# A recurrent scan of three columns per lane becomes one of four, and the held state is prepared without the gate

## The chip, the cores and the metric

The kernel runs on one core of a Trainium2 chip. The metric is the device time of one execution in microseconds, the median of several runs. Below, TensorE is PE, VectorE is DVE, ScalarE is ACT, GpSimd is POOL and SyncE is SP.

## The reference

The input `x` is (16, 32, 32, 128) in float32. It is normalised over its last dimension. From the grey image (the mean over channels) come gradient scores and a small MLP, which decides for each image whether its 1,024 tokens are read row by row or column by column. The sequence then goes through an input projection and a bidirectional GRU with 128 hidden units, and an output projection is added to `x`:

```python
def step(h, xt):
    gh = h @ whh.T + bhh
    xr, xz, xn = jnp.split(xt, 3, axis=-1)
    hr, hz, hn = jnp.split(gh, 3, axis=-1)
    r = jax.nn.sigmoid(xr + hr)
    z = jax.nn.sigmoid(xz + hz)
    n = jnp.tanh(xn + r * hn)
    h_new = (1.0 - z) * n + z * h
    return (h_new, h_new)
...
y = jnp.concatenate([yf, yb], axis=-1) @ out_w.T + out_b
return x + y.reshape(Bx, Hx, Wx, C)
```

The 1,024 steps of a direction depend on each other. The two directions are independent.

## The kernel before

The first 118 us normalise, transpose and score the images and prepare the weights: `whh` is scaled and split into float16 parts (`wsplit`) on GpSimd. After that comes the recurrence, written out in full, with no loop on the chip: 1,024 steps `r`, in each of which direction 0 (forward) and direction 1 (backward) make one step each. Hidden units lie on the 128 partitions and the 16 images of the batch along the free dimension. The order on each engine is written by hand, and semaphores join the engines.

In a step, PE (`step`) makes nine small float16 matmuls for one direction, three each for the reset gate, the candidate's hidden part and the update gate, in this order. They read `halves`, the new state split in two float16 parts. All matmuls of the recurrence are recorded on line 590. Between the two directions PE fills the bias of the next block of eight steps, and behind them one float32 matmul of that block's input gates (`fill_input`) or of the output projection (`project`, which reads the states of a block from `state`).

ACT makes for each direction the reset sigmoid (line 488, into `rpair`), the update sigmoid of the negated argument, 1 - z (line 491, into `gain`), and the tanh of the candidate (line 494, into `drive`).

DVE makes four small operations for each direction and step:

- `candidate` (line 881): a `tensor_tensor_scan` over 16 lanes of 2 columns, from `rpair` and PSUM to PSUM. It computes xn + r * hn. It waits for the reset sigmoid and, with a second wait on line 880, for the matmuls.
- `hold_state` (line 908): a `scalar_tensor_tensor` of 16 columns that computes (gain - 1) * old state into the middle column of `drive`. It waits for the update sigmoid.
- `new_state` (line 892): a `tensor_tensor_scan` over 16 lanes of 3 columns (48 columns). With the columns (0, 1 - z, 1) of `gain` and (-n, -z * h, -BIG) of `drive`, the middle result is the new state and the last is that state plus BIG, which rounds it. It waits for one semaphore, `drive_ready`, which both `hold_state` and the tanh raise.
- `split_state` (line 901): from the last two results it makes `halves`, of 32 columns.

A scan runs over all its columns in one instruction, each column's result being the last result times the first operand plus (or minus) the second. The order of DVE in step r, which the prediction follows, is candidate 0, hold 0, new state 0, candidate 1, split 0, hold 1, new state 1, split 1. In two of eight steps `add_output` (line 872, 128 columns) stands between hold 0 and new state 0, and in the first 16 steps a `select` of 960 columns (line 856).

Of the kernel before, what the change touches and what calls it, by code (L numbers as in the profile page):

```python
# [32 lines left out]
JA = 2  # L33
BIG = 1.5 * 2.0 ** 12
TINY = 3.0 * 2.0 ** -24
NORM_MIN = 2.0 ** 5
# [64 lines left out]
def build(nc, x, gamma, beta, w1t, b1, w2t, b2, in_w, in_b, wiht, whht, bih, bhh, outwt, out_b, consts, out):  # L101
# [35 lines left out]
    norm = sb("norm", [P, 2])  # L137
    scale = sb("scale", [P, 2])
    sk = sb("sk", [P, 1])
# [24 lines left out]
    lg = sb("lg", [B, 16])  # L164
    diag = sb("diag", [B, B], F16)
    ones16 = sb("ones16", [B, P], F16)
    mask = sb("mask", [P, B], I32)

    state = sb("state", [P, 2, RING + 1, 3 * B])
    drive = sb("drive", [P, 2, 3 * COLS])  # L170
    halves = sb("halves", [P, 2, 2, 2, B], F16)
    rpair = sb("rpair", [P, 2, 2 * COLS])
    gain = sb("gain", [P, 2, 3 * COLS])

# [27 lines left out]
    cast_set = sem("cast_set")  # L202
    eps_set = sem("eps_set")
    weights_set = sem("weights_set")
# [22 lines left out]
    update_ready = [sem(f"update_ready{d}") for d in range(2)]  # L227
    cand_pre = [sem(f"cand_pre{d}") for d in range(2)]
    state_ready = [sem(f"state_ready{d}") for d in range(2)]
    halves_ready = [sem(f"halves_ready{d}") for d in range(2)]  # L230
    drive_ready = [sem(f"drive_ready{d}") for d in range(2)]
    square_set = sem("square_set")
# [23 lines left out]
    def place(s, d):  # L256

        return s if d == 0 else TB - 1 - s

    def state_of(r, d):  # L260

        return state[:, d, r // TB * TB + place(r % TB, d), :].rearrange("p (n k) -> p n k", k=3)

    def thirds_of(t, e, d):

        return t[:, e, 3 * B * d:3 * B * (d + 1)].rearrange("p (n k) -> p n k", k=3)

# [69 lines left out]

    N_INIT = 11

    @block.gpsimd  # L340
    def _(g):

        g.memset(rpair[:, :, :], 0.0).then_inc(init_done, 1)
        for e in range(2):
            thirds = gain[:, e, :].rearrange("p (n k) -> p n k", k=3)
            g.memset(thirds[:, :, 0], 0.0).then_inc(init_done, 1)
            g.memset(thirds[:, :, 2], 1.0).then_inc(init_done, 1)
            thirds = drive[:, e, :].rearrange("p (n k) -> p n k", k=3)
            g.memset(thirds[:, :, 1], 0.0).then_inc(init_done, 1)
            g.memset(thirds[:, :, 2], -BIG).then_inc(init_done, 1)  # L350
        g.memset(halves[:, :, :, :, :], 0.0).then_inc(init_done, 1)
# [45 lines left out]
        link(g.tensor_scalar(w_all, w_all, sk[:, 0:1], None, ALU.mult))  # L397
        link(g.tensor_copy(parts[0], w_all))
# [5 lines left out]
    def _(act):  # L404
# [36 lines left out]

        act.wait_ge(eps_set, 1)
        act.activation(table[:, :], eps[:, :], ACT.Sqrt)
# [37 lines left out]
        def body(base, inverse, negative):  # L481
            for r in range(RING):
                q, s, e = r // TB, r % TB, r % 2
                turn = base + (r + 1)
                for d in range(2):
                    at = place(s, d) * COLS + d * B
                    act.wait_ge(reset_pre[d], turn)
                    act.activation(rpair[:, e, 2 * B * d:2 * B * (d + 1)].rearrange("p (n k) -> p n k", k=2)[:, :, 1],  # L488
                                   R[q][:, at:at + B], ACT.Sigmoid, scale=inverse).then_inc(reset_ready[d], 1)
                    act.wait_ge(update_pre[d], turn)  # L490
                    act.activation(thirds_of(gain, e, d)[:, :, 1],  # L491
                                   Z[q][:, at:at + B], ACT.Sigmoid, scale=negative).then_inc(update_ready[d], 1)
                    act.wait_ge(cand_pre[d], turn)
                    act.activation(thirds_of(drive, e, d)[:, :, 0],  # L494
                                   cand[:, (2 * e + d) * 2 * B:(2 * e + d + 1) * 2 * B].rearrange("p (n k) -> p n k", k=2)[:, :, 1],
                                   ACT.Tanh, scale=negative).then_inc(drive_ready[d], 1)

# [6 lines left out]
        with act.If(is_usual == 1):  # L504
            recurrence(NORM_MIN / TOP, -NORM_MIN / TOP)
        with act.Else():
# [4 lines left out]
    def _(pe):  # L511
# [111 lines left out]
        def project(q, d):  # L623

            h = state[:, d, q * TB:(q + 1) * TB, :].rearrange("p s (b k) -> p (s b) k", k=3)[:, :, 1]
            return mm(Y[:, d * C:(d + 1) * C], h, outw[:, d, :], start=(d == 0))
# [82 lines left out]
    def _(dve):  # L709
# [138 lines left out]
        link(v.tensor_tensor(lg[:, 7:8], lg[:, 7:8], lg[:, 4:5], ALU.mult))  # L848
        v.tensor_scalar(diag[:, :], con[0:B, C_IDENT:C_IDENT + B], lg[:, 7:8], TINY, ALU.mult, ALU.mult).then_inc(diag_set, 1)
        dve.wait_ge(mask_mm, 1)  # L850
        link(v.tensor_scalar(mask[:, :], bank[7][:, 0:B], TINY, None, ALU.is_equal))
        dve.wait_ge(seq_set, 2 * B)
# [32 lines left out]
        def new_state(base, r, d):  # L885
            e, cols = r % 2, slice(3 * B * d, 3 * B * (d + 1))
            ring = r // TB * TB + place(r % TB, d)
            turn = base + (r + 1)
            dve.wait_ge(drive_ready[d], 2 * turn - 1)
            if turn == 1:  # L890
                dve.wait_ge(update_ready[d], turn)
            v.tensor_tensor_scan(state[:, d, ring, :], gain[:, e, cols], drive[:, e, cols], 0.0,  # L892
                                 ALU.mult, ALU.subtract).then_inc(state_ready[d], 1)

        def split_state(base, r, d):
            e = r % 2
# [4 lines left out]
            v.scalar_tensor_tensor(out=halves[:, e, d, :, :], in0=new[:, :, 2].unsqueeze(1).to_broadcast([P, 2, B]),  # L901
                                   scalar=-BIG, in1=both, op0=ALU.add, op1=ALU.subtract).then_inc(halves_ready[d], 1)
# [74 lines left out]
```

## Time and profile before

| quantity | value |
|---|---|
| median of 3 runs | 1757.04 us (1756.46 to 1758.0) |
| time of the profiled execution | 1756.46 us |
| its span from first to last instruction | 1754.6 us |
| PE busy | 1626.4 us, 93% |
| DVE busy | 1497.8 us, 85% |
| ACT busy | 1204.6 us, 69% |
| POOL busy | 57.3 us, 3% |
| granted PE clock in the recurrence | 0.50 |

The median of the runs is 0.6 us above the profiled execution. Ends of matmuls are modelled, so that a busy PE need not be the bound. Starts of an instruction are to be read against the starts and ends of others: where one begins some 0.03 us after another engine's result, it was waiting for it.

### The profile page before, as it was taken

The numbers are of one execution on the slowest core, as the hardware profiler recorded it, in microseconds if no ns is written. First come the engines' busy times: TensorE is split into PE (matmuls) and PEld (weight loads), VectorE is DVE, ScalarE is ACT, GpSimd is POOL, SyncE is SP. The second block draws the span as 40 slices with busy tenths as digits, with TensorE's granted clock in tenths as the row PEclk, the third lists the DMA queues.
The fourth block names the chain that finished last, engine by engine and source line by source line (L and its number), as shares of the span: only waits on it lengthen the run. The fifth ranks groups of instructions, "written<-read, shape, count | busy, mean of one in ns | idle before, by whom it ended". The sixth has DMA issues, their size and how long they took to land.

```text
span 1754.6 us, 63588 instructions
## 1 busy us (share of the span) xinstructions
PE 1626.4 (93%) x21570; PEld 1286.7 (73%) x21570; DVE 1497.8 (85%) x9055; ACT 1204.6 (69%) x6271; POOL 57.3 (3%) x126
## 2 busy tenths in 40 slices
PE   3548999999999999999999999999999999999997
PEld 2425777777777777777777777777777777777776
DVE  7879888888888888888888888888888888888887
ACT  7935666666666666666666666666666666666666
POOL 5520000000000000000000000000000000000000
PEclk9655555555555555555555555555555555555555
DMA  5200000000000000000000000000000000000000
GB/s 165 73 7 8 12 14 11 15 11 14 12 15 11 13 13 12 13 12 15 11 15 7 13 13 13 11 14 12 14 11 15 11 14 11 13 13 13 13 13 16
DMA packets 40118, 31.17 MB, mean 18 GB/s; under 512 B 3448, under 2 KB 37624, under 8 KB 39800
## 3 DMA queue, kind: packets, MB, share of 16 engines
q1 hardware_dynamic: 39800, 27.13, 5.3%
q8 instruction: 176, 2.88, 0.7%
q14 instruction: 142, 1.16, 0.2%
HBM read 18.73 MB, written 8.39 MB: 15 GB/s over the span
## 4 chain that ended last, share of the span: by engine, by line
PE 74%; DVE 11%; ACT 10%; issue 4%; DMA 0%; POOL 0%; SPq 0%; ACTq 0%; DVEq 0%; POOLq 0%
PE bank L590 73%; DVE bank L881 5%; ACT rpair L488 3%; ACT drive L494 3%; DVE state L892 3%; DVE halves L901 2%; ACT big L430 1%; ACT seq L426 1%; ACT xin L414 0%; DMA gamma_row<-in_gamma 0%; DVE seq L856 0%; PE bank L524 0%; POOL xin L359 0%; DVE drive L908 0%; PE bank L537 0%
## 5 line engine op out<-in xcount | busy, mean ns | idle before, releaser
L590 PEld LDWEIGHTS bank<-halves,wsplit 128*128 128x128 f16 x18432 | 730.2, 107 | 359.6 <-DVE halves L901 267.5
L590 PE MATMUL bank<-halves,wsplit 128*128 128x16 f16 x18432 | 917.4, 183 | 53.8 <-DVE halves L901 45.7
L892 DVE TENSOR_TENSOR_SCAN state<-gain,drive 128x48 f32<-128x48 f32 x2048 | 527.4, 258 | 180.3 <-ACT drive L494 6.1
L590 PE MATMUL bank<-seq,wcomb 128*128 128x128 f32 x1536 | 593.0, 491 | 0.2 <-DVE seq L856 0.2
L494 ACT ACTIVATE drive<-bank 128x16 f32<-128x16 f32 x2048 | 394.6, 193 | 237.3 <-DVE bank L881 34.5
L488 ACT ACTIVATE rpair<-bank 128x16 f32<-128x16 f32 x2048 | 378.1, 185 | 243.8 <-PE bank L590 243.8
L881 DVE TENSOR_TENSOR_SCAN bank<-rpair,bank 128x32 f32<-128x32 f32 x2048 | 462.4, 226 | 11.1 <-issue 7.7
L901 DVE SCALAR_TENSOR_TENSOR halves<-state 128x32 f16<-128x32 f32 x2048 | 399.1, 195 | 35.5
L491 ACT ACTIVATE gain<-bank 128x16 f32<-128x16 f32 x2048 | 392.9, 192 | 36.7
L590 PEld LDWEIGHTS bank<-seq,wcomb 128*128 128x128 f32 x1536 | 385.9, 312 | 0.7 <-DVE seq L856 0.7
L908 DVE SCALAR_TENSOR_TENSOR drive<-gain,state 128x16 f32<-128x16 f32 x2046 | 365.0, 178 | 1.6
L590 PE MATMUL bank<-ind,bias 6*128 6x128 bf16 (+1 forms) x768 | 297.9, 389 | 0.0
L590 PE MATMUL bank<-outw,state 128*128 128x128 f32 x512 | 197.9, 491 | 0.9 <-DVE state L892 0.9
L590 PEld LDWEIGHTS bank<-outw,state 128*128 128x128 f32 x512 | 128.7, 310 | 1.0 <-DVE state L892 1.0
L590 PEld LDWEIGHTS bank<-ind,bias 6*128 6x128 bf16 x768 | 75.5, 98 | 18.1
L524 PE MATMUL bank<-con,xin 128*128 128x128 f32 x128 | 29.7, 409 | 50.2 <-POOL xin L359 50.2
L872 DVE TENSOR_TENSOR big<-bank,big 128x128 f32<-128x128 f32 x256 | 72.3, 283 | 1.7 <-PE bank L590 1.3
L524 PEld LDWEIGHTS bank<-con,xin 128*128 128x128 f32 x128 | 23.8, 214 | 55.4 <-issue 35.0
L359 POOL TENSOR_SCALAR xin<-xin,rstd,shift 128x128 f32<-128x128 f32 x96 | 45.6, 495 | 36.9 <-DVE shift L743 28.6
L426 ACT ACTIVATE seq<-bank,gb 128x512 f32<-128x512 f32 (+1 forms) x32 | 41.8, 1307 | 0.0
L430 ACT ACTIVATE big<-bank,gb 128x512 f32<-128x512 f32 (+1 forms) x32 | 41.3, 1292 | 0.0
L590 PE MATMUL bank<-obias,ones 3*128 3x128 bf16 x128 | 36.2, 282 | 0.0
(114 smaller groups left out, 203.8 us busy)
## 6 DMA issues: line engine op xcount, KB each, us to landing
xin<-in_x SPq DMA_DIRECT2D x16, 512.0 KB, 3.6
big<-in_x SPq DMA_DIRECT2D x128, 64.0 KB
out<-big SPq DMA_DIRECT2D x128, 64.0 KB
wih<-in_wiht SPq DMA_DIRECT2D x2, 384.0 KB
con<-in_consts SPq DMA_DIRECT2D x1, 424.0 KB, 5.0
whh<-in_whht SPq DMA_DIRECT2D x2, 192.0 KB
inw<-in_in_w SPq DMA_DIRECT2D x1, 128.0 KB
outw<-in_outwt SPq DMA_DIRECT2D x2, 64.0 KB
```

The costliest lines, as they stand in the source:

```text
L426: act.activation(dst.rearrange("c j p b -> c j (p b)"), src[:, :].rearrange("c (j p) -> c j p", j=4), ACT.Identity, bias=gb[:, 1:2], scale ...
L430: act.activation(dst, src[:, :].rearrange("c (j h m) -> c j h m", j=4, m=WD // TPP), ACT.Identity, bias=gb[:, 1:2], scale=gb[:, 0:1]).then ...
L488: act.activation(rpair[:, e, 2 * B * d:2 * B * (d + 1)].rearrange("p (n k) -> p n k", k=2)[:, :, 1], R[q][:, at:at + B], ACT.Sigmoid, scal ...
L491: act.activation(thirds_of(gain, e, d)[:, :, 1], Z[q][:, at:at + B], ACT.Sigmoid, scale=negative).then_inc(update_ready[d], 1)
L494: act.activation(thirds_of(drive, e, d)[:, :, 0], cand[:, (2 * e + d) * 2 * B:(2 * e + d + 1) * 2 * B].rearrange("p (n k) -> p n k", k=2)[ ...
L524: ins = nc.tensor.transpose(bank[2 * (q % 2) + half][:, j * P:(j + 1) * P], xin[:, q, 4 * half + j, :], identity)
L590: return nc.tensor.matmul(o, w, m, start=start, stop=True, skip_group_check=True)
L872: v.tensor_tensor(t, Y[:, d * C:(d + 1) * C], t, ALU.add).then_inc(y_used, 1)
L881: v.tensor_tensor_scan(cand[:, (2 * e + d) * 2 * B:(2 * e + d + 1) * 2 * B], rpair[:, e, 2 * B * d:2 * B * (d + 1)], NX[q][:, at:at + 2 * ...
L892: v.tensor_tensor_scan(state[:, d, ring, :], gain[:, e, cols], drive[:, e, cols], 0.0, ALU.mult, ALU.subtract).then_inc(state_ready[d], 1)
L901: v.scalar_tensor_tensor(out=halves[:, e, d, :, :], in0=new[:, :, 2].unsqueeze(1).to_broadcast([P, 2, B]), scalar=-BIG, in1=both, op0=ALU. ...
L908: v.scalar_tensor_tensor(out=thirds_of(drive, e, d)[:, :, 1], in0=thirds_of(gain, e, d)[:, :, 1], scalar=-1.0, in1=old[:, :, 1], op0=ALU.a ...
```

## The change

The new-state scan gets four columns per lane instead of three, 64 instead of 48. Its first operand, `zquad`, has the columns (0, K, 1 - z, 1) and its second, `rec`, has (n, -K h, K h, BIG K), with K = 2 to the 12th. The four results are n, K (n - h), K h + (1 - z) K (n - h) = K times the new state, and that plus BIG K. The states are so held K times as large. The weights `whh`, the scales of the activations and `outw` take up the factor.

`hold_state` goes. In its place `record_state`, a `tensor_tensor` of 32 columns, writes the pair (-K h, K h) of the new state into `rec` for the next step. It needs no gate. It stands right behind `split_state` for direction 0, and behind the next step's candidate 0 for direction 1. `new_state` now names three waits: `cand_ready` (tanh), `update_ready` and `rec_ready`, where it had one.

```diff
-            e, cols = r % 2, slice(3 * B * d, 3 * B * (d + 1))
+            e, cols = r % 2, slice(4 * B * d, 4 * B * (d + 1))
...
-            dve.wait_ge(drive_ready[d], 2 * turn - 1)
-            if turn == 1:
-                dve.wait_ge(update_ready[d], turn)
-            v.tensor_tensor_scan(state[:, d, ring, :], gain[:, e, cols], drive[:, e, cols], 0.0,
-                                 ALU.mult, ALU.subtract).then_inc(state_ready[d], 1)
+            dve.wait_ge(cand_ready[d], turn)
+            dve.wait_ge(update_ready[d], turn)
+            if not (isinstance(base, int) and base + r == 0):
+                dve.wait_ge(rec_ready[d], base + r)
+            v.tensor_tensor_scan(state[:, d, ring, :], zquad[:, e, cols], rec[:, e, cols], 0.0,
+                                 ALU.mult, ALU.add).then_inc(state_ready[d], 1)
...
-            both = state[:, d, slot::RING - slot, 1::3]
+            both = state[:, d, slot::RING - slot, 2::4]
...
-        def hold_state(base, r, d):
+        def record_state(r, d):
             e = r % 2
-            old = state_of((r - 1) % RING, d)
-            dve.wait_ge(update_ready[d], base + (r + 1))
-            v.scalar_tensor_tensor(out=thirds_of(drive, e, d)[:, :, 1], in0=thirds_of(gain, e, d)[:, :, 1], scalar=-1.0,
-                                   in1=old[:, :, 1], op0=ALU.add, op1=ALU.mult).then_inc(drive_ready[d], 1)
+            new = state_of(r, d)
+            v.tensor_tensor(rec[:, 1 - e, 4 * B * d:4 * B * (d + 1)].rearrange("p (n k) -> p n k", k=4)[:, :, 1:3],
+                            new[:, :, 2:3].to_broadcast([P, B, 2]),
+                            signs[:, 0:2 * B].rearrange("p (n k) -> p n k", k=2), ALU.mult).then_inc(rec_ready[d], 1)
...
                 candidate(base, r, 0)
-                if base + r > 0:
-                    hold_state(base, r, 0)
+                if not (first and r == 0):
+                    record_state((r - 1) % RING, 1)
...
                 candidate(base, r, 1)
                 split_state(base, r, 0)
-                if base + r > 0:
-                    hold_state(base, r, 1)
+                record_state(r, 0)
                 new_state(base, r, 1)
```

Ahead of the recurrence, GpSimd gets four more memsets and one multiplication of `outw` (256 columns) by 1 / K, and DVE one more operation on a [128, 1] column in place of a memset. The matmul that spreads the choice of direction over the partitions has float32 operands instead of float16:

```diff
+        link(g.tensor_scalar(outw[:, :, :], outw[:, :, :], 1.0 / K, None, ALU.mult))
...
+        v.tensor_scalar(scale[:, 2:3], sk[:, :], 1.0 / K, None, ALU.mult)
...
-        nc.tensor.matmul(bank[7][:, 0:B], ones16[:, :], diag[:, :], start=True, stop=True).then_inc(mask_mm, 1)
+        nc.tensor.matmul(bank[7][:, 0:B], con[0:B, C_ONES:C_ONES + P], diag[:, :], start=True, stop=True).then_inc(mask_mm, 1)
```

## Rows read from the trace of the kernel before

**Rows 1.** The page, part 1: busy time of each engine.

```profile
PE 1626.4 (93%) x21570; PEld 1286.7 (73%) x21570; DVE 1497.8 (85%) x9055; ACT 1204.6 (69%) x6271; POOL 57.3 (3%) x126
```


**Rows 2.** Timeline of one step: start us, length us, engine, line, operation.

```profile
1005.21 0.26 DVE L892 TENSOR_TENSOR_SCAN state<-gain,drive 128x48 f32<-128x48 f32 x1
...
1005.39 0.23 DVE L881 TENSOR_TENSOR_SCAN bank<-rpair,bank 128x32 f32<-128x32 f32 x1
1005.52 0.18 DVE L901 SCALAR_TENSOR_TENSOR halves<-state 128x32 f16<-128x32 f32 x1
1005.63 0.17 DVE L908 SCALAR_TENSOR_TENSOR drive<-gain,state 128x16 f32<-128x16 f32 x1
...
1005.76 0.42 PE L590 MATMUL bank<-halves,wsplit 128*128 128x16 f16 x9
1005.87 0.26 DVE L892 TENSOR_TENSOR_SCAN state<-gain,drive 128x48 f32<-128x48 f32 x1
1006.07 0.18 ACT L488 ACTIVATE rpair<-bank 128x16 f32<-128x16 f32 x1 [0.23 <-PE bank L590]
...
1006.17 0.20 DVE L901 SCALAR_TENSOR_TENSOR halves<-state 128x32 f16<-128x32 f32 x1
...
1006.29 0.23 DVE L881 TENSOR_TENSOR_SCAN bank<-rpair,bank 128x32 f32<-128x32 f32 x1
...
1006.77 0.26 DVE L892 TENSOR_TENSOR_SCAN state<-gain,drive 128x48 f32<-128x48 f32 x1
```


**Rows 3.** Timeline at 945 and 1003 us: candidate scans whose operands were ready.

```profile
945.06 0.18 ACT L488 ACTIVATE rpair<-bank 128x16 f32<-128x16 f32 x1
...
945.20 0.26 DVE L892 TENSOR_TENSOR_SCAN state<-gain,drive 128x48 f32<-128x48 f32 x1 [0.18 <-ACT drive L494]
...
945.38 0.22 DVE L881 TENSOR_TENSOR_SCAN bank<-rpair,bank 128x32 f32<-128x32 f32 x1
...
1002.79 0.18 ACT L488 ACTIVATE rpair<-bank 128x16 f32<-128x16 f32 x1 [0.23 <-PE bank L590]
...
1003.05 0.20 DVE L901 SCALAR_TENSOR_TENSOR halves<-state 128x32 f16<-128x32 f32 x1
1003.17 0.22 DVE L881 TENSOR_TENSOR_SCAN bank<-rpair,bank 128x32 f32<-128x32 f32 x1
```


**Rows 4.** Groups by line: busy us, mean ns of one | idle before.

```profile
L892 DVE TENSOR_TENSOR_SCAN state<-gain,drive 128x48 f32<-128x48 f32 x2048 | 527.4, 258 | 180.3 <-ACT drive L494 6.1
L881 DVE TENSOR_TENSOR_SCAN bank<-rpair,bank 128x32 f32<-128x32 f32 x2048 | 462.4, 226 | 11.1 <-issue 7.7 <-ACT rpair L488 3.4
L901 DVE SCALAR_TENSOR_TENSOR halves<-state 128x32 f16<-128x32 f32 x2048 | 399.1, 195 | 35.5
L494 ACT ACTIVATE drive<-bank 128x16 f32<-128x16 f32 x2048 | 394.6, 193 | 237.3 <-DVE bank L881 34.5
...
L488 ACT ACTIVATE rpair<-bank 128x16 f32<-128x16 f32 x2048 | 378.1, 185 | 243.8 <-PE bank L590 243.8
L908 DVE SCALAR_TENSOR_TENSOR drive<-gain,state 128x16 f32<-128x16 f32 x2046 | 365.0, 178 | 1.6
```


**Rows 5.** Timeline of VectorE at five moments: whole steps and stalls.

```profile
388.09 0.26 DVE L892 TENSOR_TENSOR_SCAN state<-gain,drive 128x48 f32<-128x48 f32 x1 [0.16 <-ACT drive L494]
...
441.33 0.26 DVE L892 TENSOR_TENSOR_SCAN state<-gain,drive 128x48 f32<-128x48 f32 x1
...
771.85 0.23 DVE L881 TENSOR_TENSOR_SCAN bank<-rpair,bank 128x32 f32<-128x32 f32 x1 [0.26 <-issue]
...
790.99 0.23 DVE L881 TENSOR_TENSOR_SCAN bank<-rpair,bank 128x32 f32<-128x32 f32 x1 [0.26 <-issue]
...
1748.63 0.26 DVE L892 TENSOR_TENSOR_SCAN state<-gain,drive 128x48 f32<-128x48 f32 x1
```


**Rows 6.** Source line 880, a separate wait instruction of VectorE.

```profile
L880 DVEq EVENT_SEMAPHORE  x2048: 21/21/131, 118.9 to 1748.7; - x187
```


**Rows 7.** Timeline before the recurrence: the last GpSimd work on the weights.

```profile
104.10 2.08 POOL L400 TENSOR_TENSOR wsplit<-whh,wsplit 128x768 f16<-128x768 f32 x1
```

More of the change, by code:

```diff
@@ L33 @@
 JA = 2
-BIG = 1.5 * 2.0 ** 12
-TINY = 3.0 * 2.0 ** -24
+K = 2.0 ** 12
+BIG = 1.5 * 2.0 ** 12 * K
 NORM_MIN = 2.0 ** 5
@@ L137, in build @@
     norm = sb("norm", [P, 2])
-    scale = sb("scale", [P, 2])
+    scale = sb("scale", [P, 3])
     sk = sb("sk", [P, 1])
@@ L164, in build @@
     lg = sb("lg", [B, 16])
-    diag = sb("diag", [B, B], F16)
-    ones16 = sb("ones16", [B, P], F16)
+    diag = sb("diag", [B, B])
     mask = sb("mask", [P, B], I32)
-    state = sb("state", [P, 2, RING + 1, 3 * B])
-    drive = sb("drive", [P, 2, 3 * COLS])
+    state = sb("state", [P, 2, RING + 1, 4 * B])
+    rec = sb("rec", [P, 2, 4 * COLS])
+    signs = sb("signs", [P, 2 * COLS])
     halves = sb("halves", [P, 2, 2, 2, B], F16)
     rpair = sb("rpair", [P, 2, 2 * COLS])
-    gain = sb("gain", [P, 2, 3 * COLS])
+    zquad = sb("zquad", [P, 2, 4 * COLS])
     bank = [ctx.enter_context(nc.psum_tensor(f"bank{i}", [P, 512], F32)) for i in range(8)]
@@ L228, in build @@
     cand_pre = [sem(f"cand_pre{d}") for d in range(2)]
+    cand_ready = [sem(f"cand_ready{d}") for d in range(2)]
     state_ready = [sem(f"state_ready{d}") for d in range(2)]
     halves_ready = [sem(f"halves_ready{d}") for d in range(2)]
-    drive_ready = [sem(f"drive_ready{d}") for d in range(2)]
+    rec_ready = [sem(f"rec_ready{d}") for d in range(2)]
     square_set = sem("square_set")
@@ L260, in state_of @@
     def state_of(r, d):
-        return state[:, d, r // TB * TB + place(r % TB, d), :].rearrange("p (n k) -> p n k", k=3)
-    def thirds_of(t, e, d):
-        return t[:, e, 3 * B * d:3 * B * (d + 1)].rearrange("p (n k) -> p n k", k=3)
+        return state[:, d, r // TB * TB + place(r % TB, d), :].rearrange("p (n k) -> p n k", k=4)
     block = ctx.enter_context(nc.Block())
@@ L336, in _ @@
         sp.wait_ge(out_done, 16 * NBLK)
-    N_INIT = 11
+    N_INIT = 15
     @block.gpsimd
@@ L344, in _ @@
         for e in range(2):
[L345 to L350, printed above, removed]
+            quad = zquad[:, e, :].rearrange("p (n k) -> p n k", k=4)
+            g.memset(quad[:, :, 0], 0.0).then_inc(init_done, 1)
+            g.memset(quad[:, :, 1], K).then_inc(init_done, 1)
+            g.memset(quad[:, :, 3], 1.0).then_inc(init_done, 1)
+            rows = rec[:, e, :].rearrange("p (n k) -> p n k", k=4)
+            g.memset(rows[:, :, 1:3], 0.0).then_inc(init_done, 1)
+            g.memset(rows[:, :, 3], BIG).then_inc(init_done, 1)
+        pairs = signs[:, :].rearrange("p (n k) -> p n k", k=2)
+        g.memset(pairs[:, :, 0], -1.0).then_inc(init_done, 1)
+        g.memset(pairs[:, :, 1], 1.0).then_inc(init_done, 1)
         g.memset(halves[:, :, :, :, :], 0.0).then_inc(init_done, 1)
@@ L396, in _ @@
         g.wait_ge(square_set, 1)
-        link(g.tensor_scalar(w_all, w_all, sk[:, 0:1], None, ALU.mult))
+        link(g.tensor_scalar(w_all, w_all, scale[:, 2:3], None, ALU.mult))
         link(g.tensor_copy(parts[0], w_all))
@@ L440, in image @@
                 evacuate(rnd, q, (1,))
-        act.wait_ge(eps_set, 1)
+        act.wait_ge(cast_set, 1)
         act.activation(table[:, :], eps[:, :], ACT.Sqrt)
@@ L490, in body @@
                     act.wait_ge(update_pre[d], turn)
-                    act.activation(thirds_of(gain, e, d)[:, :, 1],
+                    act.activation(zquad[:, e, 4 * B * d:4 * B * (d + 1)].rearrange("p (n k) -> p n k", k=4)[:, :, 2],
                                    Z[q][:, at:at + B], ACT.Sigmoid, scale=negative).then_inc(update_ready[d], 1)
                     act.wait_ge(cand_pre[d], turn)
-                    act.activation(thirds_of(drive, e, d)[:, :, 0],
+                    act.activation(rec[:, e, 4 * B * d:4 * B * (d + 1)].rearrange("p (n k) -> p n k", k=4)[:, :, 0],
                                    cand[:, (2 * e + d) * 2 * B:(2 * e + d + 1) * 2 * B].rearrange("p (n k) -> p n k", k=2)[:, :, 1],
-                                   ACT.Tanh, scale=negative).then_inc(drive_ready[d], 1)
+                                   ACT.Tanh, scale=inverse).then_inc(cand_ready[d], 1)
         def recurrence(inverse, negative):
@@ L504, in _ @@
         with act.If(is_usual == 1):
-            recurrence(NORM_MIN / TOP, -NORM_MIN / TOP)
+            recurrence(NORM_MIN / (TOP * K), -NORM_MIN / (TOP * K))
         with act.Else():
@@ L623, in project @@
         def project(q, d):
-            h = state[:, d, q * TB:(q + 1) * TB, :].rearrange("p s (b k) -> p (s b) k", k=3)[:, :, 1]
+            h = state[:, d, q * TB:(q + 1) * TB, :].rearrange("p s (b k) -> p (s b) k", k=4)[:, :, 2]
             return mm(Y[:, d * C:(d + 1) * C], h, outw[:, d, :], start=(d == 0))
@@ L848, in _ @@
         link(v.tensor_tensor(lg[:, 7:8], lg[:, 7:8], lg[:, 4:5], ALU.mult))
-        v.tensor_scalar(diag[:, :], con[0:B, C_IDENT:C_IDENT + B], lg[:, 7:8], TINY, ALU.mult, ALU.mult).then_inc(diag_set, 1)
+        v.tensor_scalar(diag[:, :], con[0:B, C_IDENT:C_IDENT + B], lg[:, 7:8], None, ALU.mult).then_inc(diag_set, 1)
         dve.wait_ge(mask_mm, 1)
-        link(v.tensor_scalar(mask[:, :], bank[7][:, 0:B], TINY, None, ALU.is_equal))
+        link(v.tensor_copy(mask[:, :], bank[7][:, 0:B]))
         dve.wait_ge(seq_set, 2 * B)
```

10 lines of the change are left out of this document (4 added, 6 removed).

## The prediction, made before the change was run

> **What bounds the kernel now.** I read the page's busy times first, then the timeline of single steps, then the groups by line. PE is busy 93% and DVE 85% of the span [rows 1], so neither share says what sets a step. The timeline does. Two closed loops of waits run through a step, and both take 1.56 us [rows 2].
>
> Loop A is direction 0's own recurrence. New state 0 starts at 1005.21; split 0 at 1005.52, just behind its end; PE's matmuls at 1005.76; the reset sigmoid at 1006.07; candidate 0 at 1006.29; the next new state 0 at 1006.77. Each begins 0.02 to 0.06 us after what it needs, so nothing in it has slack: 1.56 us.
>
> Loop B goes through the other direction, by the order of DVE. New state 0 at 1005.21, candidate 1 at 1005.39, new state 1 at 1005.87, split 1 at 1006.17, candidate 0 at 1006.29, new state 0 at 1006.77. That is 0.18 + 0.48 + 0.30 + 0.12 + 0.48 = 1.56 us [rows 2]. The reader is to see that 0.18 and 0.12 are no waits for data. At 945 us the reset sigmoid had ended at 945.24, and the candidate scan still began only at 945.38, 0.18 behind the start of the 48-column scan before it. At 1003 us it had ended at 1002.97, and the candidate began at 1003.17, 0.12 behind the start of the split [rows 3]. So I take 0.18 as the time for which a 48-column scan keeps the next scan out, and 0.12 as that of a 32-column split.
>
> The regular step averages (441.33 - 388.09) / 34 = 1.566 us over steps 161 to 195, where new state 0 stands at those times [rows 5]. Not every step is regular. At 771.85 and 790.99, twelve steps apart, candidate 1 comes 0.26 us late with nothing to wait for; 12 x 1.566 is 18.79, the rows are 19.14 apart, so the stall cost 0.35. DVE issues 10.5 instructions a step (eight operations, two separate waits, half an output addition or its wait), so 12.2 steps are 128 instructions, and I take one such stall for every 128. From step 161 to step 1023 there are 862 steps in 1748.63 - 388.09 = 1360.54 us, of which 862 x 1.566 = 1349.89 are regular. The 10.65 left over, by 862 / 12.2 = 71 stalls, are 0.15 us a stall.
>
> **The scan.** Sixteen more columns. Their price isn't in the trace for this form, so I bound it. From a 32-column split to a 16-column hold it is 195 - 178 = 17 ns for 16 columns. From the 32-column candidate scan to the 48-column state scan it is 258 - 226 = 32 ns, though the first has its operands in PSUM [rows 4]. I take 33, since it is the same operation, and keep 17 as the low end. The Trainium skill (DVE: opcode table, instruction layouts, handler registers and perf-mode slots; 6. Datapath and trigger behaviour) says that this scan feeds each result back and so runs at half throughput; by it the 32 is the columns' own price, and the 17 would belong to other operations only.
>
> This price is paid in a different number of places by each loop. Loop A has one new-state scan in full: 1.566 + 0.033 = 1.599 us. Loop B has it twice. New state 1 ends 0.033 later, and so does split 1. And new state 0 keeps candidate 1 out for 0.18 + 0.033, if the time for which a scan holds the next one grows as its length does. That makes 1.56 + 0.066 = 1.626. I take off 0.004, because a candidate that stands straight behind another operation is the shorter by up to 0.01 (0.22 at 945.38 against 0.23) [rows 3]. So loop B sets the step: 1.622, which is 0.056 more than now, and over 1,023 steps 57.3 us. In the first 15 a long select replaces part of the waits, and hold no longer delays it; I leave 0.4 us of their 0.8 out: 56.9 us.
>
> **Hold against record.** Each costs DVE one operation. The record has 32 columns, so it is like the split: 195 ns in place of 178, and 0.12 instead of 0.11 before the next may start. It hides in the wait for tanh. Split 0 starts at 1005.52 and new state 1 at 1005.87 [rows 2]; 0.11 and 0.12 leave 0.12 us free. With an output addition in front of new state 0 the room is nearly gone, and 0.01 to 0.02 missing in 256 steps would be 4 us; I charge nothing and keep it for the range. What hold's wait for the update gate gives back is nothing in a regular step: hold 1 ended at 1005.80 and new state 1 started at 1005.87, behind the tanh.
>
> **The waits.** Where two waits are named, one stays on the operation and the second is an instruction of 21 ns of its own, 2,048 of them for line 880 [rows 6]; its gate is passed early. The change gives `new_state` two more named waits. The first named, `cand_ready`, is the late one and should stay on the scan. Update gate and record are done by then, so the separate wait is passed while tanh runs: no charge, at worst 2 x 0.021 a step. It is two more instructions per step, 12.5 in all, so 128 of them are 10.2 steps instead of 12.2: 100 stalls instead of 84, 16 x 0.15 = 2.4 us.
>
> **Pitches.** `rec` and `zquad` are written at a pitch of 16 bytes, where it was 12. The reset sigmoid writes at 8 bytes in 185 ns, the tanh at 12 bytes in 193 [rows 4]. Another 8 ns on each tanh would be 2 x 0.008 x 1,023 = 16 us in loop B; the low end is nothing. The two rows are of different functions, so I take nothing, and put the 16 in the range. The Trainium skill (SBUF — State Buffer; Door 1: The DMA port swizzle) speaks against the change here: an access that crosses to a new 16-byte line pays a penalty, and at the new pitch each column has a line of its own. The same rule calls a pitch of four float32 values free; by the one half of it the sum is 16 us higher, by the other as it stands.
>
> **Ahead of the recurrence.** The multiplication of `outw` is hidden: GpSimd ends its weights at 106.2 us [rows 7], and the recurrence starts at about 118, behind DVE's scores. One 256-column operation against 2.08 us for 768 is 0.7 us. Uncovered it would cost that. The memsets lie in GpSimd's idle start. For the float32 mask matmul and one small DVE operation I estimate 0.3 us on the path.
>
> **Sum.** 56.9 + 2.4 + 0.3 = 59.6 us on the profiled execution's 1756.46 is 1816.1, and the median of the runs is 0.6 above it: 1816.7, predicted 1817. With the pitches' 16, or with the candidates' 0.004 and the record's 4 us, it reaches 1832; down to 1806 if the hold time grows by 0.023 instead of 0.033.
>
> **The rivals.** (1) Loop A alone counts, because the next scan is let in at the same 0.18 after a longer scan. Then loop B is 1.56 + 0.033 and A sets the step: 0.033 x 1,023 = 33.8, with 2.7 of the small terms 1793.5. For it: 0.18 may be a fixed time; against: 0.12 behind the 32-column split shows that it depends on what stands in front. (2) A column costs 17 / 16 ns: loop B 1.594, 0.028 x 1,023 = 28.6, so 1788. Against it is the scans' own 32 ns. (3) The new waits fall on the path: 43 us more, 1860, if the late wait becomes the separate instruction. Rows show the early one there. (4) Faster: `hold_state`'s release, not the tanh, is what starts new state now, and added columns are free. It decides once the scan's length adds less per step than the hold gave up. The largest prize is all the stalls, 84 x 0.15 = 12.6: 1744, and the scan would have to add under 0.012 a step. Against it: hold ends 0.07 before new state 1 starts [rows 2]. (5) PE is the bound and hides the scan: 1757 + 2.7 = 1760. PE's 93% speaks for it; that its matmuls start 0.06 behind the split's end (1005.70 to 1005.76) against.
>
> **How the numbers follow.** The forecast, 1806 to 1832, gets 0.60; rival 1 0.13; rival 2 0.09; rival 3 and a mishap beyond 1832 of pitch and record together 0.12; rival 4 0.03; rival 5 0.03. The range goes from 1788, which takes in both cheap cases, to 1834: over 8 in 10. Within 0.2% (3.5 us) is what a measurement can't tell from no change. Rival 4 makes faster 0.03, rival 5 is at that edge and makes same 0.03, all else is slower, 0.94.
>
> **What would show it.** The state scan at 0.29 us; candidate 1 starting 0.21 behind new state 0; candidate 0 starting 0.12 behind split 1, with its reset sigmoid long done; steps of 1.62 us; late instructions every 10.2 steps. Steps of 1.60, with candidate 0 right behind its sigmoid, would be rival 1. The prediction is wrong if DVE's hold times don't follow the columns, or if PE or ACT turns out longer at the new pitch.

## The result and the profile after

The changed kernel takes 1811.9 us (median of four runs, 1810.38 to 1812.55), the kernel before 1756.99 us: 1.0321 times as long, with a 95% interval of 1.0305 to 1.0338. It is slower by 55 us, as forecast (1817, between 1788 and 1834). The profiled execution of the changed kernel is a little above the median: 1813.18 us, span 1811.4.

The page's busy times, part 1, of the changed kernel, against [rows 1]:

```profile
PE 1675.6 (93%) x21571; PEld 1283.2 (71%) x21571; DVE 1562.2 (86%) x9056; ACT 1228.2 (68%) x6271; POOL 58.5 (3%) x131
```

PE's share is the same 93% and DVE's went from 85% to 86%, so the shares show nothing of where 55 us went. The timeline of one step does. It is the changed kernel's answer to [rows 2], with ACT's reset sigmoid of direction 0:

```profile
1008.96 0.29 DVE L895 TENSOR_TENSOR_SCAN state<-zquad,rec 128x64 f32<-128x64 f32 x1
...
1009.17 0.20 DVE L883 TENSOR_TENSOR_SCAN bank<-rpair,bank 128x32 f32<-128x32 f32 x1
1009.29 0.21 DVE L904 SCALAR_TENSOR_TENSOR halves<-state 128x32 f16<-128x32 f32 x1
...
1009.64 0.29 DVE L895 TENSOR_TENSOR_SCAN state<-zquad,rec 128x64 f32<-128x64 f32 x1
1009.84 0.19 ACT L490 ACTIVATE rpair<-bank 128x16 f32<-128x16 f32 x1 [0.24 <-PE bank L592]
...
1009.97 0.21 DVE L904 SCALAR_TENSOR_TENSOR halves<-state 128x32 f16<-128x32 f32 x1
...
1010.10 0.22 DVE L883 TENSOR_TENSOR_SCAN bank<-rpair,bank 128x32 f32<-128x32 f32 x1
...
1010.58 0.29 DVE L895 TENSOR_TENSOR_SCAN state<-zquad,rec 128x64 f32<-128x64 f32 x1 [0.18 <-ACT rec L496]
```

Loop B reads: new state 0 at 1008.96, candidate 1 0.21 later, new state 1 0.47 later, split 1 0.33, candidate 0 0.13, new state 0 0.48: 1.62 us. The two places where the scan's length enters are 0.21 (it was 0.18) and 0.33 (it was 0.30). The third thing to see is at candidate 0. Its reset sigmoid ended at 1009.84 + 0.19 = 1010.03, and the candidate began 0.07 us later, where 0.03 is what a signal takes. It no longer waits for its data but for its turn on DVE: loop A has 0.03 to 0.04 us to spare, and loop B sets the step.

The groups by line, answering to [rows 4] (busy us, mean ns of one | idle before), and the projection's matmul, which reads `state`:

```profile
L895 DVE TENSOR_TENSOR_SCAN state<-zquad,rec 128x64 f32<-128x64 f32 x2048 | 597.1, 292 | 168.9 <-ACT rec L496 135.0
...
L496 ACT ACTIVATE rec<-bank 128x16 f32<-128x16 f32 x2048 | 406.1, 198 | 264.4 <-DVE bank L883 51.2
...
L490 ACT ACTIVATE rpair<-bank 128x16 f32<-128x16 f32 x2048 | 382.5, 187 | 252.0 <-PE bank L592 252.0
...
L904 DVE SCALAR_TENSOR_TENSOR halves<-state 128x32 f16<-128x32 f32 x2048 | 440.1, 215 | 34.9
L883 DVE TENSOR_TENSOR_SCAN bank<-rpair,bank 128x32 f32<-128x32 f32 x2048 | 434.4, 212 | 8.7 <-issue 5.3 <-ACT rpair L490 3.4
...
L910 DVE TENSOR_TENSOR rec<-state,signs 128x32 f32<-128x32 f32 x2047 | 370.9, 181 | 3.0
...
L592 PE MATMUL bank<-outw,state 128*128 128x128 f32 x512 | 208.2, 511 | 0.9 <-DVE state L895 0.9
```

The state scan went from 258 to 292 ns: 34 for 16 columns. The split went from 195 to 215 with the same 32 columns, and the tanh from 193 to 198. The 195 is a mean of two cases: read one by one, split 0 went from 189 to 215 and split 1, which starts some 0.035 us behind its scan's end in both kernels, from 201 to 215. The candidate scan got shorter without any change to it, 226 to 212.

New state 0 at four moments of the changed kernel, for the first step, for steps 84 and 114, and for step 1023:

```profile
123.58 0.27 DVE L895 TENSOR_TENSOR_SCAN state<-zquad,rec 128x64 f32<-128x64 f32 x1
...
273.65 0.29 DVE L895 TENSOR_TENSOR_SCAN state<-zquad,rec 128x64 f32<-128x64 f32 x1 [0.18 <-ACT rec L496]
...
322.21 0.29 DVE L895 TENSOR_TENSOR_SCAN state<-zquad,rec 128x64 f32<-128x64 f32 x1 [0.18 <-ACT rec L496]
...
1805.23 0.29 DVE L895 TENSOR_TENSOR_SCAN state<-zquad,rec 128x64 f32<-128x64 f32 x1
```

Thirty regular steps take 322.21 - 273.65 = 48.56 us, 1.619 each, against 1.566 [rows 5]. The span grew by 56.8 us. Of it, 1,008 regular steps make 1,008 x 0.053 = 53. The first new state stands 3.2 us later than before (it was at 120.37 there), but in the variants e3a to e7 of the changed kernel, whose code up to it is the same, it stands anywhere from 118.9 to 123.4, so this is scatter ahead of the recurrence. The rest is the first 15 steps, with a select, 0.5, and what follows the last new state, 0.1. The stalls cost as much as before.

### The profile page after: what moved, and what is told of

The parts are those of the page before. It is cut to its first block, busy times and chain, and to the rows that moved or that the text cites. A ratio compares the mean times of both kernels' runs of the same rounds, so it can differ in the third digit from the quotient of the medians.

```text
span 1811.4 us, 65643 instructions
## 1 busy us (share of the span) xinstructions
PE 1675.6 (93%) x21571; PEld 1283.2 (71%) x21571; DVE 1562.2 (86%) x9056; ACT 1228.2 (68%) x6271; POOL 58.5 (3%) x131
## 4 chain that ended last, share of the span: by engine, by line
PE 61%; DVE 20%; ACT 12%; issue 7%; DMA 0%; POOL 0%; SPq 0%; DVEq 0%; ACTq 0%; POOLq 0%
PE bank L592 60%; DVE bank L883 7%; DVE state L895 6%; ACT rec L496 6%; DVE halves L904 3%; ACT rpair L490 3%; ACT big L432 1%; ACT seq L428 1%; DMA gamma_row<-in_gamma 0%; DVE seq L858 0%; DVE stats L729 0%; PE bank L526 0%; ACT xin L416 0%; PE bank L539 0%; DVE weighted L755 0%
## 5 line engine op out<-in xcount | busy, mean ns | idle before, releaser
L592 PEld LDWEIGHTS bank<-halves,wsplit 128*128 128x128 f16 x18432 | 712.0, 106 | 420.7 <-DVE halves L904 292.6
L592 PE MATMUL bank<-halves,wsplit 128*128 128x16 f16 x18432 | 897.9, 182 | 62.8 <-DVE halves L904 51.0
L895 DVE TENSOR_TENSOR_SCAN state<-zquad,rec 128x64 f32<-128x64 f32 x2048 | 597.1, 292 | 168.9 <-ACT rec L496 135.0
L496 ACT ACTIVATE rec<-bank 128x16 f32<-128x16 f32 x2048 | 406.1, 198 | 264.4 <-DVE bank L883 51.2
L904 DVE SCALAR_TENSOR_TENSOR halves<-state 128x32 f16<-128x32 f32 x2048 | 440.1, 215 | 34.9
L883 DVE TENSOR_TENSOR_SCAN bank<-rpair,bank 128x32 f32<-128x32 f32 x2048 | 434.4, 212 | 8.7 <-issue 5.3
L493 ACT ACTIVATE zquad<-bank 128x16 f32<-128x16 f32 x2048 | 407.9, 199 | 31.9
L910 DVE TENSOR_TENSOR rec<-state,signs 128x32 f32<-128x32 f32 x2047 | 370.9, 181 | 3.0
L592 PE MATMUL bank<-outw,state 128*128 128x128 f32 x512 | 208.2, 511 | 0.9 <-DVE state L895 0.9
L592 PEld LDWEIGHTS bank<-outw,state 128*128 128x128 f32 x512 | 139.3, 321 | 1.0 <-DVE state L895 1.0
```

Of the source, the lines that this page charges most:

```text
L493: act.activation(zquad[:, e, 4 * B * d:4 * B * (d + 1)].rearrange("p (n k) -> p n k", k=4)[:, :, 2], Z[q][:, at:at + B], ACT.Sigmoid, scal ...
L496: act.activation(rec[:, e, 4 * B * d:4 * B * (d + 1)].rearrange("p (n k) -> p n k", k=4)[:, :, 0], cand[:, (2 * e + d) * 2 * B:(2 * e + d ...
L592: return nc.tensor.matmul(o, w, m, start=start, stop=True, skip_group_check=True)
L883: v.tensor_tensor_scan(cand[:, (2 * e + d) * 2 * B:(2 * e + d + 1) * 2 * B], rpair[:, e, 2 * B * d:2 * B * (d + 1)], NX[q][:, at:at + 2 * ...
L895: v.tensor_tensor_scan(state[:, d, ring, :], zquad[:, e, cols], rec[:, e, cols], 0.0, ALU.mult, ALU.add).then_inc(state_ready[d], 1)
L910: v.tensor_tensor(rec[:, 1 - e, 4 * B * d:4 * B * (d + 1)].rearrange("p (n k) -> p n k", k=4)[:, :, 1:3], new[:, :, 2:3].to_broadcast([P, ...
```

## The experiments

The chips differ by some microseconds: the kernel before took 1757 to 1758 us beside the runs e1 to e4, and 1751.5 to 1752 beside e5 to e12. So each time is read as a ratio to the kernel before on the same chip, or by the step in the trace. The step is the surer of the two. The changed kernel with an added operation at the same place took 1810.5 us on the chip of e4 and 1811.3 on that of e5 to e8 (e7), at a step of 1.617 in both, so it did not get faster where the kernel before did, and a ratio from there stands some 0.003 higher. A step below is the median distance from one new state 0 to the next, over the whole recurrence, or the rows shown.

**The columns alone (e1).** The kernel before, with hold, its order and its one wait, and a fourth column per lane (first operand 0, second 0) behind the three:

```diff
-    state = sb("state", [P, 2, RING + 1, 3 * B])
+    state = sb("state", [P, 2, RING + 1, 4 * B])
...
+            g.memset(thirds[:, :, 3], 0.0).then_inc(init_done, 1)
...
-            e, cols = r % 2, slice(3 * B * d, 3 * B * (d + 1))
+            e, cols = r % 2, slice(4 * B * d, 4 * B * (d + 1))
```

> The kernel before, with hold_state and its single wait, but a fourth column per lane in the state scan that does nothing (64 columns, pitch 16 bytes). Theory (loop B pays the scan twice): the step becomes 1.62 us and the time about 1809, nearly all of the change; the 2.4 us of the added wait instructions stay away. Rival (only loop A pays): steps of 1.60, 1791. Rival (the record, its place or the three waits cost the time, not the columns): under 1775.

Measured: 1812.83 us, 1.0304 of the kernel before (1.0285 to 1.0323). The changed kernel has 1.0321 (1.0305 to 1.0338), so the two can't be told apart. The step is 1.620. Groups by line of e1, state scan and split:

```profile
L894 DVE TENSOR_TENSOR_SCAN state<-gain,drive 128x64 f32<-128x64 f32 x2048 | 597.6, 292 | 156.4 <-ACT drive L496 98.2
...
L903 DVE SCALAR_TENSOR_TENSOR halves<-state 128x32 f16<-128x32 f32 x2048 | 441.0, 215 | 34.9
```

The whole cost of the change is in the four-column layout. Record, order and three waits add nothing that can be measured. No run has the wider pitch without the added columns, so the two are told apart only by the lengths of single operations.

**A small operation at three places (e3a, e3b, e4).** The changed kernel plus a memset of 16 columns of an unused tile. The three diffs are one line at different places:

```diff
                 candidate(base, r, 1)
+                v.memset(junk[:, :], 0.0)      # e3a
                 split_state(base, r, 0)
                 record_state(r, 0)
+                v.memset(junk[:, :], 0.0)      # e4
                 new_state(base, r, 1)
                 split_state(base, r, 1)
+                v.memset(junk[:, :], 0.0)      # e3b
```

> The changed kernel with a 16-column memset of an unused tile between candidate 1 and split 0, once a step. It lengthens loop A alone. I estimate that such an operation holds the next one by 0.08 us. Theory (B binds at 1.62, A has 0.03 us to spare): 0.05 us a step, about 1864. Rival (A binds): the full 0.08, about 1895. 1.2 us more come from eight more stalls.

> The changed kernel with the same memset between split 1 and the next candidate 0. It lengthens loop B alone at first. Theory (B binds): the full 0.08 us a step, about 1895, so more than the same operation in front of split 0. Rival (A binds at 1.60 and B lies under it): less than in front of split 0, 0.05 us or so, about 1864.

> The changed kernel with the same memset behind record 0, in front of new state 1, where DVE waits for tanh. Theory: that place is in no loop, so nothing but 1.2 us of stalls, about 1813. Rival (the record with its 32 columns fills the wait, or DVE as a whole is the bound): 0.08 us a step, 1895.

Measured: 1809.44 us, ratio 1.0285 (1.0267 to 1.0302); 1818.79, 1.0347 (1.0323 to 1.0371); 1810.45, 1.0294 (1.0275 to 1.0312). The estimate of 0.08 us for the memset was wrong: it moved candidate 0 back by 0.024 us only, and split 0 by 0.018. The step of e3b is 1.630 against 1.619, that of e3a and e4 1.617 to 1.618. The order is the one that theory gives, but the effects are near what the runs can tell, and the numbers forecast for e3a and e3b missed. So the test was made again with a larger operation.

**A 32-column operation at the same places (e5, e6, e7).** The line is `v.tensor_tensor(junk[:, :], signs[:, 0:2 * B], signs[:, 0:2 * B], ALU.mult)`, in front of split 0 (e5), in front of candidate 0 (e6) and behind record 0 (e7):

```diff
                 candidate(base, r, 1)
+                v.tensor_tensor(junk[:, :], signs[:, 0:2 * B], signs[:, 0:2 * B], ALU.mult)      # e5
                 split_state(base, r, 0)
                 record_state(r, 0)
+                v.tensor_tensor(junk[:, :], signs[:, 0:2 * B], signs[:, 0:2 * B], ALU.mult)      # e7
                 new_state(base, r, 1)
                 split_state(base, r, 1)
+                v.tensor_tensor(junk[:, :], signs[:, 0:2 * B], signs[:, 0:2 * B], ALU.mult)      # e6
```

> The changed kernel with one more 32-column operation (tensor_tensor on an unused tile, of the record's size) between candidate 1 and split 0. The memset held the next operation by only 0.02 us; the record holds it by about 0.10. It lengthens loop A alone. Theory (B binds at 1.62, A has 0.03 to spare): 0.10 - 0.03 = 0.07 us a step, about 1884 with the stalls. Rival (A binds): 0.10 a step, about 1915.

> The changed kernel with the same operation between split 1 and the next candidate 0. It lengthens loop B. Theory (B binds): the 0.10, less some 0.015 by which the candidate scan is shorter when its operands have waited, so 0.085 a step, about 1900, more than in front of split 0. Rival (A binds): less than in front of split 0.

> The changed kernel with the same operation behind record 0, in front of new state 1. Theory: DVE waits there for tanh, the record's start and the scan's are 0.22 us apart, so two such operations just fit: 0 to 0.02 us a step, 1813 to 1833. Rival (DVE's sum of work is the bound): 0.10 a step, 1915.

Measured: e5 1861.36 us, ratio 1.0633 (1.0615 to 1.065); e6 1911.56, 1.0915 (1.0896 to 1.0933); e7 1811.28, 1.0344 (1.0327 to 1.0361). One step of DVE in e5, the added operation at 1001.22:

```profile
1000.90 0.29 DVE L896 TENSOR_TENSOR_SCAN state<-zquad,rec 128x64 f32<-128x64 f32 x1
1001.11 0.20 DVE L884 TENSOR_TENSOR_SCAN bank<-rpair,bank 128x32 f32<-128x32 f32 x1
1001.22 0.17 DVE L930 TENSOR_TENSOR junk<-signs 128x32 f32<-128x32 f32 x1
1001.31 0.21 DVE L905 SCALAR_TENSOR_TENSOR halves<-state 128x32 f16<-128x32 f32 x1
...
1001.58 0.29 DVE L896 TENSOR_TENSOR_SCAN state<-zquad,rec 128x64 f32<-128x64 f32 x1
1001.90 0.21 DVE L905 SCALAR_TENSOR_TENSOR halves<-state 128x32 f16<-128x32 f32 x1
1002.08 0.23 DVE L884 TENSOR_TENSOR_SCAN bank<-rpair,bank 128x32 f32<-128x32 f32 x1
...
1002.57 0.29 DVE L896 TENSOR_TENSOR_SCAN state<-zquad,rec 128x64 f32<-128x64 f32 x1 [0.18 <-ACT rec L497]
```

Candidate 1 to split 0 is 0.20 us, where it was 0.12. The added operation costs loop A 0.077 us, and the step is 1.667, 0.048 more. The 0.03 that is missing is loop A's room. Split 1 to candidate 0 is now 0.18 instead of 0.13: here the candidate waits for its sigmoid again, and loop A sets the step. The same in e6, the added operation at 1000.88:

```profile
999.74 0.29 DVE L896 TENSOR_TENSOR_SCAN state<-zquad,rec 128x64 f32<-128x64 f32 x1 [0.18 <-ACT rec L497]
999.95 0.20 DVE L884 TENSOR_TENSOR_SCAN bank<-rpair,bank 128x32 f32<-128x32 f32 x1
...
1000.42 0.29 DVE L896 TENSOR_TENSOR_SCAN state<-zquad,rec 128x64 f32<-128x64 f32 x1
1000.74 0.21 DVE L905 SCALAR_TENSOR_TENSOR halves<-state 128x32 f16<-128x32 f32 x1
1000.88 0.18 DVE L934 TENSOR_TENSOR junk<-signs 128x32 f32<-128x32 f32 x1
1000.98 0.22 DVE L884 TENSOR_TENSOR_SCAN bank<-rpair,bank 128x32 f32<-128x32 f32 x1
...
1001.47 0.29 DVE L896 TENSOR_TENSOR_SCAN state<-zquad,rec 128x64 f32<-128x64 f32 x1 [0.18 <-ACT rec L497]
```

Split 1 to candidate 0 is 0.24 instead of 0.13, and the step is 1.73 in these rows, 1.721 in the median: 0.102 more, all that the operation holds its successor. One operation of the same kind holds its successor for 0.077 in one place, of which 0.048 reach the step, and for 0.102 in the other, of which all do. And in e7, with the added operation at 1002.56:

```profile
1002.00 0.29 DVE L896 TENSOR_TENSOR_SCAN state<-zquad,rec 128x64 f32<-128x64 f32 x1
...
1002.46 0.18 DVE L911 TENSOR_TENSOR rec<-state,signs 128x32 f32<-128x32 f32 x1
1002.56 0.18 DVE L932 TENSOR_TENSOR junk<-signs 128x32 f32<-128x32 f32 x1
1002.67 0.29 DVE L896 TENSOR_TENSOR_SCAN state<-zquad,rec 128x64 f32<-128x64 f32 x1
...
1003.61 0.29 DVE L896 TENSOR_TENSOR_SCAN state<-zquad,rec 128x64 f32<-128x64 f32 x1 [0.18 <-ACT rec L497]
```

It stands in the 0.21 us between record 0 and new state 1, and the step is 1.61 here, 1.617 in the median. It costs nothing. DVE's sum of work is not the bound.

**Two more columns (e8).** As e1, with five columns per lane, 80 in all:

```diff
-            e, cols = r % 2, slice(3 * B * d, 3 * B * (d + 1))
+            e, cols = r % 2, slice(5 * B * d, 5 * B * (d + 1))
```

> The kernel before with two idle columns per lane in the state scan, 80 columns at a pitch of 20 bytes. Against 64 columns, theory (loop B pays each column twice, 0.033 us per 16 columns and scan): another 0.066 us a step, 1.687, about 1881. Rival (once): 1.653, about 1846. What the pitch adds to tanh, split and scan is seen in their own lengths; for 12 to 16 bytes it was 0.005, 0.020 and 0.

Measured: 1884.39 us, ratio 1.0758 (1.074 to 1.0776). One step of e8:

```profile
1001.03 0.33 DVE L894 TENSOR_TENSOR_SCAN state<-gain,drive 128x80 f32<-128x80 f32 x1
1001.27 0.20 DVE L883 TENSOR_TENSOR_SCAN bank<-rpair,bank 128x32 f32<-128x32 f32 x1
...
1001.74 0.33 DVE L894 TENSOR_TENSOR_SCAN state<-gain,drive 128x80 f32<-128x80 f32 x1
...
1002.72 0.33 DVE L894 TENSOR_TENSOR_SCAN state<-gain,drive 128x80 f32<-128x80 f32 x1 [0.18 <-ACT drive L496]
```

New state 0 to candidate 1 is 0.24 (0.18 with 48 columns, 0.21 with 64), the scan is 0.33 long, the step 1.69, in the median 1.691. That is 0.071 more than e1's 1.620, for 16 more columns: twice 0.033 and 0.005. Split (216 ns) and tanh (199) didn't grow again.

**The waits (e9, e10, e11).** e9 names the second wait in every step of the kernel before. e10 lets candidate name one wait instead of two, by raising one semaphore from both sources. e11 is the changed kernel with e10's edit.

```diff
             dve.wait_ge(drive_ready[d], 2 * turn - 1)      # e9
-            if turn == 1:
-                dve.wait_ge(update_ready[d], turn)
+            dve.wait_ge(update_ready[d], turn)
```

```diff
-            run(G_N, parts).then_inc(hn_ready[d], 1)       # e10, e11
+            run(G_N, parts).then_inc(reset_ready[d], 1)
...
-            dve.wait_ge(reset_ready[d], turn)
-            dve.wait_ge(hn_ready[d], turn)
+            dve.wait_ge(reset_ready[d], 2 * turn)
...
-                pe.wait_ge(reset_ready[o], others)
+                pe.wait_ge(reset_ready[o], 2 * others)
```

> The kernel before, with the wait for update_ready named in new_state in every step and not in the first alone. That adds one separate wait instruction to each state scan, 2,046 in all. Theory (they are passed while DVE waits for tanh, and only make VectorE's stalls come every 10.2 steps instead of 12.2): 16 more stalls, 2.4 us, so 1.0014 times the kernel before. Rival (each costs its 21 ns in the loop): 0.042 us a step, 43 us, 1.024. Rival (nothing at all): 1.000.

> The kernel before, with the matmuls of the candidate's hidden part raising the same semaphore as the reset sigmoid, so that candidate names one wait and 2,048 separate wait instructions go. Theory: stalls every 15.1 steps instead of 12.2, 16 fewer, so 2.4 us less, 0.9986 times the kernel before, with the regular step at 1.566 us. Rival (the separate wait stands in the loop): 0.02 to 0.04 us a step less, 0.976 to 0.988. It would be a version below both kernels, by little.

> The changed kernel with the same merged semaphore, so that VectorE has 10.5 instructions a step as the kernel before has. Theory: the step stays at 1.62 us and the stalls fall back by 2.4 us, about 1.031 times the kernel before instead of 1.032. Rival (the added waits are a large part of the change): under 1.02.

Measured: e9 1749.24 us, ratio 0.9989 (0.9978 to 0.9999); e10 1740.19, 0.9927 (0.9912 to 0.9942); e11 1796.2, 1.0251 (1.0233 to 1.0268). All three are faster than forecast. The page has a queue of kind instruction whose packets follow the number of DVE's instructions (packets, MB, share), here of the kernel before, then of the changed one, then of e10:

```profile
q14 instruction: 142, 1.16, 0.2%
```

```profile
q14 instruction: 158, 1.29, 0.2%
```

```profile
q14 instruction: 126, 1.03, 0.2%
```

The count of pages (one packet for 128 instructions of DVE) moved as forecast, by 16 up and 16 down. Their cost didn't. In e10 the steps 214 to 468 and the last one stand at

```profile
470.51 0.26 DVE L890 TENSOR_TENSOR_SCAN state<-gain,drive 128x48 f32<-128x48 f32 x1
...
866.88 0.26 DVE L890 TENSOR_TENSOR_SCAN state<-gain,drive 128x48 f32<-128x48 f32 x1
...
1733.37 0.26 DVE L890 TENSOR_TENSOR_SCAN state<-gain,drive 128x48 f32<-128x48 f32 x1
```

(866.88 - 470.51) / 254 = 1.5605 us a step. From step 15 to step 1023 e10 takes 1573.6 us, of which 1,008 x 1.5605 = 1573.0 are regular, so its stalls cost 0.6 us in all. The kernel before has 1591.6 in the same stretch and the changed kernel 1644.5. Taking off the usual length of each step leaves some 13.0 us of stalls in both. In e11 1.5 are left, in e9 10.5. In the kernel before the chain of waits shows stalls as candidates that wait for nothing:

```profile
DVE bank L881 <- issue: 7.7, 31, 0.3
```

In e10 and e11 the chain of waits has no such row any more. The stretch from step 15 to step 1023 takes 1631.6 us in e11, 13 less than in the changed kernel. e9 still has such rows, and one of them is not at a candidate:

```profile
DVE halves L900 <- issue: 1.9, 12, 0.2
```

In all these traces the stalls begin at one and the same place in each run of 128 DVE instructions, so it can be told which instruction stands there, and what the step is longer by. In the kernel before it is a candidate 31 times, at 0.32 us each: 9.9 of the 13.0. In the changed kernel it is candidate 1 24 times, 0.33 each, and new state 1 23 times, 0.12 each. In e9 it is split 0 24 times, 0.24 each, just behind candidate 1 and its separate wait. In e10 it is candidate 0 24 times, and costs nothing. At all other places of the kernel before and the changed one a stall adds at most 0.18 us to its step, and often nothing.

So a page crossed is cheap in itself. It costs much at a candidate that has a separate wait in front of it, or just behind one. That this wait keeps DVE from taking in its next instructions ahead is my reading; the runs show only that without it nearly all of the cost is gone.

The regular step is 0.006 us shorter in e10 and e9 (1.560) than in the trace of the kernel before. But that trace is from a chip on which the kernel took 1757 us, against 1752.0 beside e9 and e10, and 5 us are 0.005 a step. No trace of it was taken there, so a shorter regular step is not shown. The stalls alone account for what the runs on one chip show: 12.4 us less of them in e10, 11.8 us less time; 2.5 less in e9, 2.8 less time.

e10 beats both kernels: 0.9927 of the one before (0.9912 to 0.9942).

**The late wait as a separate instruction (e12).** The changed kernel with two names exchanged:

```diff
-            dve.wait_ge(cand_ready[d], turn)
             dve.wait_ge(update_ready[d], turn)
+            dve.wait_ge(cand_ready[d], turn)
```

> The changed kernel with the names of two waits of new_state exchanged: update_ready first and cand_ready second, so that the wait for tanh, the late one, becomes the separate instruction. It prices the rival of the prediction in which the late wait is the separate one. By its price, the 21 ns of the instruction on each of the two state scans of loop B: 0.042 us a step, 43 us over the changed kernel, about 1855. If a separate wait costs nothing wherever it stands: no difference.

Measured: 1930.85 us, ratio 1.1018 (1.1 to 1.1037). Timeline of e12: new state 1, the tanh of direction 0, new state 0 and the next new state 1:

```profile
1004.33 0.29 DVE L895 TENSOR_TENSOR_SCAN state<-zquad,rec 128x64 f32<-128x64 f32 x1
...
1005.04 0.20 ACT L496 ACTIVATE rec<-bank 128x16 f32<-128x16 f32 x1 [0.20 <-DVE bank L883]
...
1005.33 0.29 DVE L895 TENSOR_TENSOR_SCAN state<-zquad,rec 128x64 f32<-128x64 f32 x1 [0.23 <-issue]
...
1006.06 0.29 DVE L895 TENSOR_TENSOR_SCAN state<-zquad,rec 128x64 f32<-128x64 f32 x1
```

The tanh ends at 1005.04 + 0.20 = 1005.24, and the scan starts 0.09 us later instead of 0.03. The step is 1.73, 1.729 in the median: 0.110 more, 0.055 for each of loop B's two state scans. The stalls rose as well, from 13.0 to 18.8 us: at a state scan, which now stands behind the late wait, one costs 0.35 us. The price forecast, 0.021, was the length of the wait instruction itself and much too low.

## Why the prediction was right, and where it was off

**Which loop sets the step.** Right. A was predicted at 1.599 and B at 1.622, and the step is 1.619. That B binds and A has 0.03 us of room is shown by e5 and e6, where the added operation reaches the step with 0.048 of its 0.077 in A and with all of its 0.102 in B, by the candidate that starts 0.07 behind its sigmoid, and by e8, where 16 columns cost 0.071. Rival 1, that A alone counts, would have given 1.60, and falls with them.

**The price of a column.** Right: 34 ns for 16 columns at 64 (292 against 258), 33 again at 80 (325), against the forecast 33. The hold time grows with it, 0.18, 0.21, 0.24. Rival 2, 17 ns for 16, falls. The Trainium skill (DVE: opcode table, instruction layouts, handler registers and perf-mode slots; 6. Datapath and trigger behaviour) says that the scan runs at half throughput. The trace goes with it, with 2.1 ns a column against 1.1 between the 16- and the 32-column operations [rows 4]; those two differ in more than their columns, so the half itself is not shown.

**What the sum left out inside the step.** The term of 0.056 us was 0.053. It hides larger ones that cancel, so that it came so near is in part luck. Split 1 holds a candidate 0 that is ready for 0.132 us instead of 0.118 (its own length went up by 14 ns), and each tanh is 5 ns longer: together some 0.024 more. The two candidate scans are shorter: 0.02 for candidate 1, nearly 0.01 for candidate 0, where I had taken off 0.004 in all. For candidate 0 the kernel before shows the same fall, from 229 to 221 ns, in the few steps in which its operands were ready. What shortens candidate 1 further is open. I had called the pitches nothing. They are not: nothing but the pitch changed for split 1 and tanh, in e1 too. The two loops were also not started from one number, A from the mean step of 1.566 and B from the 1.56 of the rows; from 1.566, B would have been 1.628.

**The pitch.** The Trainium skill (SBUF — State Buffer; Door 1: The DMA port swizzle) says that an access crossing to a new 16-byte line pays. The traces agree in part. From 12 to 16 bytes split 1 grew by 14 ns, the tanh by 5, the projection's matmul from 491 to 511 (506 in e1). Split 0's larger growth is not all pitch: behind the memset of e3a it takes 198 ns at the same pitch, where it takes 215 without it. From 16 to 20 bytes split and tanh grew by 1 each (e8), and there each column had a line of its own already. The matmul does not follow, it got shorter again at 20 bytes:

```profile
L592 PE MATMUL bank<-outw,state 128*128 128x128 f32 x512 | 201.4, 497 | 1.0 <-DVE state L894 1.0
```

The rule's other half, a pitch of four float32 values for free, does not hold against the 14 ns.

**Record and hold.** Right in that the exchange costs the step nothing. The record takes 181 ns, where 195 were forecast and the hold took 178. Its place is free: e7 put another 32 columns behind it at no cost.

**The waits.** The step that failed. The early separate waits cost nothing in the loop, as said. But 2.4 us for 16 more stalls at 0.15 each was wrong. There are 16 more pages, and the stalls cost 13.0 us in both kernels. The average price of a stall can't be carried over to other instructions; it depends on which of them stands at the page's edge, and nearly all of it went with the candidate's separate wait (e10, e11). Rival 3's price was wrong too: had the late wait been the separate one, it would have been 0.110 a step and not 0.042.

**Ahead of the recurrence.** 0.3 us was forecast and 3.2 came in the profiled execution. The start of the recurrence scatters by 4.6 us between kernels with the same code before it, so that the 0.3 is neither shown nor refuted.

**The remaining rivals.** Rival 4 (hold's release) falls with e1, which keeps hold and is as slow. Rival 5 (PE as the bound) falls with each experiment that lengthened DVE alone and the step with it.

## What to carry to other kernels

In a recurrence whose engines are all partly idle, look for every closed loop through a step, those that run through the order of another direction's instructions on one engine too, and count in how many of its arcs an operation's length stands: here 33 ns stood twice, and the step grew by 53 ns. Where a start trails its data by more than the usual signal time (0.07 against 0.03 us here), look at the instruction in front of it: that is where the second arc hid. Where an instruction names several waits, let the late one stay on the instruction (0.11 us a step here), and where two sources can raise one semaphore, the separate wait can go altogether (0.7% here).

## What the hardware showed that I had not expected

- A scan of 32 columns took 229 ns at the median where it waited for its operands. Where they were ready it took 221 or 222 behind the split and 202 or 203 behind the 64-column scan, and it made no difference whether they had been ready for 0.06 or 0.12 us (changed kernel, e12). The recorded length of a DVE operation depends on what stands in front of it, not on its columns alone.
- A separate wait of 21 ns costs nothing when it is passed early and 55 ns per instruction when it is the late one (e12).
- The stalls every 128 DVE instructions, visible as 142, 158 and 126 packets in one queue, cost 13 us in one kernel and 0.6 in the next, which differs in one separate wait. One and the same place at the edge, candidate 0, cost 0.31 us with the wait and nothing without it.
- A memset of 16 columns holds the next operation by 0.02 us only, an operation of 32 columns with two inputs by 0.08 to 0.10.
